# Sums of the softmax taken from two columns of ones in the value matrix, in place of accumulation on ScalarE

## The edit

The value matrix gets two more columns in the copy for tile 0: column 265 is one on the partitions of tile 0's keys and zero on the others, column 266 the other way round. The first of the two attention matmuls then gives, beside the unscaled result of tile 0, the sums of exponentials of both tiles. The exponentials on ScalarE no longer accumulate their sums, the reciprocal on VectorE reads the two sums from PSUM, and it stands just before the residual sum in the same step. The semaphore of the attention matmuls now counts each of the two.

```diff
--- before.py
+++ after.py
@@ -150,7 +150,7 @@
         a_sb = tmp("a_sb", [P, KD, B, KG])
         c_sb = tmp("c_sb", [P, B * KEYS])
 
-        v_sb = tmp("v_sb", [P, B, 2, XW])
+        v_sb = tmp("v_sb", [P, B, 2, XW + 2])
         wg_sb = tmp("wg_sb", [E, D])
         wg_mean = tmp("wg_mean", [E, 2])
         wg_mid = tmp("wg_mid", [E, D])
@@ -167,7 +167,6 @@
         score = tmp("score", [P, 2, 2, KEYS])
         nmax = tmp("nmax", [P, 2, 2])
         prob = tmp("prob", [P, 2, 2, KEYS])
-        psum_row = tmp("psum_row", [P, 2, 2])
         pinv = tmp("pinv", [P, 2, 2])
         pT = tmp("pT", [P, 2, P])
         x1 = tmp("x1", [P, X1, 2, RW])
@@ -424,7 +423,7 @@
             for start, stop in ((0, 48), (48, 80), (80, 104)):
                 pool.dma_start(out[T + start:T + stop, :], zeros[start:stop, 0:D]).then_inc(y_added, 16)
             pool.memset(a_sb[:, :, :, KG - 1:KG], -float(D) ** -1.5).then_inc(mean_col_made, 1)
-            pool.memset(v_sb[:], 0.0).then_inc(values_zeroed, 1)
+            pool.memset(v_sb[:, :, :, 0:XW], 0.0).then_inc(values_zeroed, 1)
             pool.wait_ge(consts, n)
 
             def routing_constants(part):
@@ -613,7 +612,7 @@
                     p = s - 3
                     act.wait_ge(pT_made, p + 1)
                     if p > 1:
-                        act.wait_ge(att_made, p - 1)
+                        act.wait_ge(att_made, 2 * (p - 1))
                     act.copy(pT[:, p % 2], ps_pT).then_inc(pT_copied, 1)
                 if due(s, 1):
 
@@ -640,9 +639,8 @@
                     act.wait_ge(score_scaled, p + 1)
                     if p > 1:
                         act.wait_ge(pT_made, p - 1)
-                        act.wait_ge(pinv_made, p - 1)
                     for t in range(2):
-                        ins = act.activation(prob[:, r, t], score[:, r, t], ACT.Exp, bias=nmax[:, r, t:t + 1], accum_out=psum_row[:, r, t:t + 1])
+                        ins = act.activation(prob[:, r, t], score[:, r, t], ACT.Exp, bias=nmax[:, r, t:t + 1])
                     ins.then_inc(probs_made, 1)
                 if due(s, 4):
                     p = s - 4
@@ -786,6 +784,9 @@
             dve.memset(wk_sb[CR:P, 1, :], 0.0).then_inc(padded, 1)
             dve.memset(wv_sb[CR:P, 1, :], 0.0).then_inc(padded, 1)
             dve.memset(wgT[:, :, E:EW], -float(D) ** -1.5).then_inc(padded, 1)
+            for t in range(2):
+                dve.memset(v_sb[t * KEYS:(t + 1) * KEYS, :, 0, XW + t], 1.0)
+                dve.memset(v_sb[(1 - t) * KEYS:(2 - t) * KEYS, :, 0, XW + t], 0.0)
             dve.memset(x1[:, :, :, XW + 1:RW], 0.0)
             dve.memset(zeros_bf[:], 0.0).then_inc(zeroed, 1)
             dve.memset(gathered[:], 0.0).then_inc(gathered_zeroed, 1)
@@ -848,7 +849,7 @@
                 for b in (2 * two, 2 * two + 1):
                     made = slice(b % 2 * KEYS, (b % 2 + 1) * KEYS)
                     for t in range(2):
-                        dve.tensor_tensor(v_sb[t * KEYS:(t + 1) * KEYS, b, t], bank[5 + 2 * two][made, 0:XW], bv_sb[made], ALU.add).then_inc(values_made, 1)
+                        dve.tensor_tensor(v_sb[t * KEYS:(t + 1) * KEYS, b, t, 0:XW], bank[5 + 2 * two][made, 0:XW], bv_sb[made], ALU.add).then_inc(values_made, 1)
 
 
             n = 0
@@ -961,7 +962,9 @@
 
                     p = s - 4
                     r = p % 2
-                    dve.wait_ge(att_made, p + 1)
+                    dve.wait_ge(att_made, 2 * p + 1)
+                    dve.reciprocal(pinv[:, r], ps_att[0][:, XW:XW + 2]).then_inc(pinv_made, 1)
+                    dve.wait_ge(att_made, 2 * p + 2)
                     dve.wait_ge(xg_copied, p + 1)
                     dve.wait_ge(pinv_made, p + 1)
                     dve.wait_ge(x1_stored[p % X1], 16 * (2 * (p // X1) + 1))
@@ -970,10 +973,6 @@
                         ins = dve.scalar_tensor_tensor(out=x1[:, p % X1, t, 0:XW], in0=ps_att[t][:, 0:XW], scalar=pinv[:, r, t:t + 1],
                                                        in1=x_sb[:, p % XR, t], op0=ALU.mult, op1=ALU.add)
                     ins.then_inc(x1_made, 1)
-                if due(s, 3):
-                    p = s - 3
-                    dve.wait_ge(probs_made, p + 1)
-                    dve.reciprocal(pinv[:, p % 2], psum_row[:, p % 2]).then_inc(pinv_made, 1)
                 if due(s, 2):
 
                     p = s - 2
@@ -1272,9 +1271,8 @@
                     pe.wait_ge(pT_copied, p + 1)
                     pe.wait_ge(x1_made, p)
                     pe.wait_ge(values_made, 4 * (p // PB // 2 + 1))
-                    for t in range(2):
-                        ins = pe.matmul(ps_att[t][:, 0:XW], pT[:, p % 2, :], v_sb[:, p // PB, t], start=True, stop=True)
-                    ins.then_inc(att_made, 1)
+                    pe.matmul(ps_att[0][:, 0:XW + 2], pT[:, p % 2, :], v_sb[:, p // PB, 0], start=True, stop=True).then_inc(att_made, 1)
+                    pe.matmul(ps_att[1][:, 0:XW], pT[:, p % 2, :], v_sb[:, p // PB, 1, 0:XW], start=True, stop=True).then_inc(att_made, 1)
                 if s == 0:
                     key_biases()
                     value_weights()
```

## What the kernel has to compute

```python
# x: (4, 1024, 256), ctx: (4, 64, 192), all fp32
query = jnp.einsum('bqi,ih->bqh', layernorm(x), Wq) + bq
key = jnp.einsum('bkt,th->bkh', ctx, Wk) + bk
value = jnp.einsum('bkt,th->bkh', ctx, Wv) + bv
scores = jnp.einsum('bqh,bkh->bqk', query, key) / sqrt(256)
weights = jax.nn.softmax(scores, axis=-1)
x = x + jnp.einsum('bqk,bkh->bqh', weights, value)
...
x = x + moe(layernorm(x), ...)
```

## Baseline

| | before |
|---|---|
| Median of 3 runs (lowest to highest) | 527.46 us (526.78 to 529.58) |
| Time of the profiled execution | 527.03 us |
| Its span | 525.3 us |
| Mean granted TensorE clock | 0.968 |
| TensorE matmuls busy | 490.9 us (93%) |
| VectorE busy | 311.7 us (59%) |
| ScalarE busy | 288.3 us (55%) |
| GpSimd busy | 259.2 us (49%) |

### Profiler output for the unedited kernel

One profiled execution on the slowest core, in us unless ns is written; L12 is line 12 of the kernel. 1 busy time (PEld: TensorE's weight loads), 2 busy tenths in 40 slices (PEclk: granted clock), 3 DMA queues, 4 the chain that ended last, 5 costly groups with the idle time before them and its releaser, 6 DMA issues. The chain is left out here.

```text
span 525.3 us, 9863 instructions
## 1 busy us (share of the span) xinstructions
PE 490.9 (93%) x3422; PEld 469.4 (89%) x3424; DVE 311.7 (59%) x845; ACT 288.3 (55%) x721; POOL 259.2 (49%) x310
## 2 busy tenths in 40 slices
PE   6987976999999999999999999999999999999990
PEld 4876854799999999999999999999999999999990
DVE  7568888476556664666466545665575556553440
ACT  3699993364645464645565555654655455534330
POOL 8456663644542645354454544464554465533332
PEclk9999975899999999999999999999999999999996
DMA  5867542261551255234434343444345233321221
GB/s 165 297 207 188 185 137 75 77 229 23 130 127 32 40 137 119 51 71 105 120 56 121 66 113 60 122 89 87 54 121 128 36 65 54 57 32 15 31 32 14
DMA packets 46322, 50.80 MB, mean 97 GB/s; under 512 B 10676, under 2 KB 42028, under 8 KB 46272
## 3 DMA queue, kind: packets, MB, share of 16 engines
q0 software_dynamic: 15040, 18.33, 21.4%
q1 hardware_dynamic: 29872, 31.32, 18.9%
q10 hardware_dynamic: 1360, 0.53, 0.4%
HBM read 32.41 MB, written 17.73 MB: 95 GB/s over the span
## 5 line engine op out<-in xcount | busy, mean ns | idle before, releaser
L562 POOL DMA_INDIRECT out_dram<-y_out,unit_token x72 | 120.9, 1679 | 189.0 <-issue 118.6
L696 ACT ACTIVATE h_f<-bank,b1T 128x384 f32<-128x384 f32 (+1 forms) x192 | 104.6, 554 | 100.2 <-PE bank L1360 99.4
L1091 DVE CAST h_hi<-h_f 128x384 fp32r<-128x384 f32 (+1 forms) x192 | 70.0, 365 | 149.4 <-ACT h_f L696 147.2
L1356 PE MATMUL bank<-in_hi,w_hi 128*128 128x384 f32 (+1 forms) x384 | 126.2, 329 | 0.1
L1360 PE MATMUL bank<-in_lo,w_hi 128*128 128x384 f32 (+1 forms) x384 | 125.3, 326 | 0.0
L1357 PE MATMUL bank<-in_hi,w_lo 128*128 128x384 f32 (+1 forms) x384 | 125.1, 326 | 0.0
L1379 PE MATMUL bank<-w_hi,h_hi 128*128 128x256 f32 (+1 forms) x432 | 123.1, 285 | 0.1
L1380 PE MATMUL bank<-w_lo,h_hi 128*128 128x256 f32 (+1 forms) x432 | 121.6, 282 | 0.0
L1381 PE MATMUL bank<-w_hi,h_lo 128*128 128x256 f32 (+1 forms) x432 | 121.6, 282 | 0.0
L1096 DVE TENSOR_TENSOR h_lo<-h_f,h_hi 128x384 fp32r<-128x384 f32 (+1 forms) x192 | 99.6, 523 | 0.0
L719 ACT ACTIVATE y_out<-y_sum,gate_of 128x256 f32<-128x256 f32 (+1 forms) x72 | 35.4, 508 | 85.4 <-issue 57.2
(11 more groups left out here) (175 smaller groups left out, 679.9 us busy)
## 6 DMA issues: line engine op xcount, KB each, us to landing
w_raw<-in_L_ffn_W_dram SPq DMA_DIRECT2D x16, 1024.0 KB, 6.0
out_dram<-x SPq DMA_DIRECT2D x16, 256.0 KB
rows_scratch<-x SPq DMA_DIRECT2D x16, 256.0 KB
x_sb<-in_x_dram SPq DMA_DIRECT2D x15, 256.0 KB, 3.1
out_dram<-y_out,unit_token POOLq DMA_INDIRECT x72, 3.9
b_wide<-in_L_ffn_b_dram SPq DMA_DIRECT2D x8, 128.0 KB, 3.0
gathered<-rows_scratch,unit_token POOLq DMA_INDIRECT x63, 2.9
wq_sb<-in_L_xattn_Wq_dram ACTq DMA_DIRECT2D x1, 256.0 KB, 3.5
```

The lines of the kernel that those rows point to most:

```text
L562: pool.indirect_dma_start(out[:, :], bass.IndirectOffsetOnAxis(ap=unit_token[0:n_rows, u, j:j + 1], axis=0), y_out[0:n_rows, u % 2, j, :], ...
L696: act.activation(h_f32[:, chunk % 3, 0:N], ps_up[chunk % 3][:, 0:N], ACT.Gelu, bias=cols(b1T, HC * e + c, 1)).then_inc(gelu_made, 1)
L1091: dve.tensor_copy(h_hi[u % 2][:, c, 0:N], h_f32[:, chunk % 3, 0:N]).then_inc(h_hi_made, 1)
L1356: pe.matmul(to, w1_hi[par][:, k, cut], hi, start=(k == 0), stop=False)
```

## Measured

The kernel needs nearly the same time, 0.31% more.

| | before | after |
|---|---|---|
| Median (lowest to highest), 22 runs each | 527.09 us (526.57 to 530.08) | 529.25 us (527.83 to 530.26) |
| Ratio to before, 95% interval | | 1.0031 (1.0021 to 1.0041) |
| Time of the profiled execution | 527.03 us | 530.26 us |
| Its span | 525.3 us | 528.3 us |
| Residual sum of pair 0 / 5 / 15 starts at | 22.76 / 42.67 / 80.75 us | 22.34 / 42.45 / 83.37 us |

What follows compares the result with a forecast made beforehand. The prediction took ScalarE to set the pace in most of the attention stage. A gain of 2.2 us less 0.3 us of loss gave 1.9 us, from 527.5 to 525.6 us, with a range of 522.8 to 528.6 us.

Steps and rivals of the forecast that it cites:

- 2.2 us of gain: ScalarE, attention stage: removed accumulator reads at about 0.09 us each, two per step in some 12 of 16 steps, save 2.2 us.
- 0.3 us of loss: VectorE, attention stage: the reciprocal moved right before the residual sum was charged 0.3 us in all.
- time lost in the attention stage reaches the end: Attention stage, about 20 to 82 us: everything behind it waits for it, so time won there reaches the end almost whole.
- nine sums are delayed by 0.15 us plus the wait for the result, mostly into ScalarE's backlog; 0.3 us in all: VectorE, nine steps without a matmul wait: the reciprocal delays the residual sum, mostly into ScalarE's backlog; 0.3 us charged in all.
- the reciprocal did run under the second matmul: VectorE, seven steps: it waits for attention matmuls anyway, 6.3 us in all, so the 0.15 us reciprocal can hide there.
- ScalarE sets the pace in 12 of 16 steps, so its reads are worth 2.2 us: Attention stage: ScalarE has no slack in some 12 of 16 steps, so removing two reads in each saves 2.2 us.
- Each read was sized right: ScalarE exponentials: an accumulator read costs about 0.09 us, not the 0.22 us of its record, because records overlap.
- The prediction's way to the slower side: Attention matmul, reciprocal, sum, square set the step and TensorE's clock falls before 72 us: about 530.5 us; slower case 0.12.

## Afterwards

### Why the prediction was wrong

The prediction said 525.6 us, by 2.2 us of gain less 0.3 us of loss; the kernel took 529.25 us. Both terms failed, that of the loss more. What it had right is that time lost in the attention stage reaches the end: in the profiled execution 2.62 us at the last residual sum, 3.0 us in the span.

Pair n below is the n-th pair of token tiles, of 16; its residual sum is the operation that writes x from the attention's result.

**The main cause is the place of the reciprocal on VectorE.** With the reciprocal moved to right before the residual sum, and the sums of exponentials still accumulated on ScalarE, the kernel took 529.95 us against 527.05 us, ratio 1.0052: 2.9 us lost by that move alone. With the whole change, but the reciprocal issued earlier in the eight steps with routing work, it took 526.77 us against 526.95 us, ratio 0.9996. VectorE in the same routing step, first before:

```profile
65.26 0.45 DVE L919 TENSOR_TENSOR tokens_hot<-tile_hot,token_no 128x576 f16<-128x576 f16 x1
65.63 0.89 DVE L970 SCALAR_TENSOR_TENSOR x<-bank,pinv,x_sb 128x265 f32<-128x265 f32 x2
66.44 0.15 DVE L976 RECIPROCAL pinv<-psum_row 128x2 f32<-128x2 f32 x1
66.51 0.45 DVE L987 SCALAR_TENSOR_TENSOR score<-bank,rstd,c_sb 128x64 f32<-128x64 f32 x2
```

and after:

```profile
66.83 0.45 DVE L920 TENSOR_TENSOR tokens_hot<-tile_hot,token_no 128x576 f16<-128x576 f16 x1
67.20 0.16 DVE L966 RECIPROCAL pinv<-bank 128x2 f32<-128x2 f32 x1
67.55 0.90 DVE L973 SCALAR_TENSOR_TENSOR x<-bank,pinv,x_sb 128x265 f32<-128x265 f32 x2 [0.19 <-issue]
68.36 0.46 DVE L986 SCALAR_TENSOR_TENSOR score<-bank,rstd,c_sb 128x64 f32<-128x64 f32 x2
```

Before, the reciprocal's result was used a step later, and the next operation started 0.07 us behind it. After, the next operation is the one that needs its result: it starts 0.35 us behind, 0.16 us of reciprocal and 0.19 us idle. The way through VectorE gets 0.28 us longer.

0.35 us is not the price of every such pair. The gates of the experts have a reciprocal too; in the trace before, the operation that waits for its result starts 0.21 us behind it:

```profile
62.17 0.17 DVE L945 RECIPROCAL ginv<-gsum 128x4 f32<-128x4 f32 x1
62.38 0.19 DVE L953 TENSOR_TENSOR x<-gexp,ginv 128x32 f32<-128x32 f32 x1
```

Why the residual sum starts later than that is open. In the program five waits stand between its reciprocal and it, two of them behind the one for the reciprocal, and two waits in the case of the gates; no run changed them.

The Trainium skill (VectorE: DVE Perf Modes, The DRAIN you can't avoid) says that a read of what the operation before has just written needs a semaphore or one operation between the two, and that eight copies in a row took the same time with a semaphore behind each as with one behind the last, so that the semaphore cost nothing extra. The first is how the kernel is built, and the operation between them is what the version with the earlier reciprocal uses; no run here leaves both out. The second does not hold for these short operations: 0.35 us with the wait against 0.08 us with independent work behind the reciprocal, and with the gates' reciprocal 0.21 against 0.11 us; here the measurement decides.

**The step "nine sums are delayed by 0.15 us plus the wait for the result, mostly into ScalarE's backlog; 0.3 us in all".** The event was right and its number not: this term was too small, and the delays were not absorbed as it had them. One such sum costs 0.28 us or more, and most of the delays add up. In the trace with the reciprocal moved alone, whose clock is at 1.00 from 42 to 74 us, the ten pairs from 5 to 15 took 39.92 us against 38.08 us: 1.84 us, plus 0.28 us at pair 5. Nearly all of it falls on six of the nine sums that VectorE came to late (pairs 5, 7, 8, 11, 12 and 15, 0.28 to 0.44 us each). The other three (pairs 1, 9 and 13) cost next to nothing, at most 0.08 us. Where VectorE waited for the matmul (pairs 0, 2, 3, 4, 6, 10 and 14), the reciprocal did run under the second matmul and cost nothing, as the prediction said.

**The step "ScalarE sets the pace in 12 of 16 steps, so its reads are worth 2.2 us".** Each read was sized right, two exponentials went from 0.67 to 0.48 us. But an engine that is busy all the time does not have to be the one that paces. With the reads alone taken away the kernel took 526.06 us against 527.05 us, ratio 0.9977: 1.0 us, of which the trace shows 0.68 us by pair 5 and 0.17 us over the ten pairs behind it. From 50 to 60 us of the trace before, VectorE is busy for 8.96 of 10 us, much of it chains of small routing operations that wait for one another, and the next residual sum stands behind them in its order:

```profile
57.04 0.22 DVE L888 TENSOR_REDUCE choice<-same 128x8 f32<-128x64 f32 x1
57.30 0.23 DVE L889 TENSOR_TENSOR hot<-first_slot,choice 128x64 bf16<-128x64 f32 x1
57.56 0.19 DVE L953 TENSOR_TENSOR x<-gexp,ginv 128x32 f32<-128x32 f32 x1
57.77 0.90 DVE L970 SCALAR_TENSOR_TENSOR x<-bank,pinv,x_sb 128x265 f32<-128x265 f32 x2
```

ScalarE ran full beside it, but little waited for it.

**The clock.** The prediction's way to the slower side combined a longer chain with an earlier fall of the clock, for 530.5 us. The first half of it is what happened; the final fall, near 72 us before, even came later. In the profiled execution of after there is a dip besides. TensorE is through with its early work at about 41.75 us and waits for the sum; timeline of TensorE, then two windows:

```profile
41.15 0.60 PE L1261 MATMUL bank<-ident,x_sb 128*128 128x128 f32 x4
43.41 0.61 PE L1270 MATMUL bank<-zeros_bf 128*128 128x256 bf16 x4 [1.66 <-DVE x L973]
43.85 1.06 PE L1274 MATMUL bank<-v_sb,pT 128*128 128x267 f32 x2
...
42.00:44.00 2.00, 0.59 (x5) 0.56 (x6) 1.77 (x7) 1.61 (x7) 1.69 (x6) 0.97 0.16 16
44.00:46.00 2.00, 2.00 (x8) 1.39 (x7) 0.39 (x3) 1.75 (x8) 0.90 (x4) 0.50 0.72 203
```

Before, that idle stretch was 1.02 us and the clock stayed at 1.00. It was 1.40 us with the reads alone taken away and 1.29 us with the reciprocal moved alone, both at 1.00. After, it is 1.66 us, the clock falls to 0.50 (1.2 GHz), and the two attention matmuls of pair 6 take 1.06 and 1.09 us; in another execution of the same kernel, they take 0.62 and 0.61 us, as TensorE had idled 1.67 us there and kept 1.00. It has a dip of its own some 15 us earlier, behind an idle stretch of 1.81 us, and the profiled execution of after has the same 1.81 us there without a dip. The Trainium skill (TensorE: Matmul & The Clock Gate, What's actually happening) says that the activity monitor runs freely and does not start with the kernel, and that the number of matmuls at the lower clock therefore changes from run to run of one kernel. If that is so, the same stretch can lower the clock in one execution and not in the next; both places in the two traces agree with that.

The account of the trace of after, at the sum of pair 15, against before: 0.48 us won by pair 4 (36.89 against 37.37 us), 0.26 us lost at pair 5, where the reciprocal stands in the way, 1.55 us from there to pair 15 (measured in the execution without the dip at this place), and 1.29 us for the dip (40.92 less 39.63 us). That gives 2.62 us, and the sum starts 2.62 us later (83.37 against 80.75 us). The execution without the dip at 44 us shows that not every run pays for it. What it costs in the median of 22, 2.2 us above before, is not shown: matmuls of zeros put into the idle stretch, which shortened it to 1.02 us, left the median at 529.26 us. Nor is the cost of the two columns by themselves: with the reciprocal issued earlier, they and the gain from the reads together come out at 0.2 us below before, where the reads alone gave 1.0 us. Also open is 0.4 us (with the move alone: 0.7 us) that these traces lose behind the table of slots, in the experts.

### What to carry to other kernels

Before work is moved off a fully busy engine, ask what the other engines find behind their own queues once it is faster: follow the operation that ends the step, here the residual sum, and see what stands ahead of it in its engine's order. A small operation whose result the next instruction of the same engine needs costs its run and the wait (0.35 us here, 0.21 us in another pair of this kernel); put it ahead of an independent operation and it costs about 0.1 us. Read that price from the trace, for the pair at hand. When sums come with the matmul's result they also come late, so look for the slot of the follow-up before making the trade.

### What the runs showed of the hardware that was not expected

- A 128x2 reciprocal on VectorE occupies it for 0.07 to 0.08 us when independent work follows, though its record says 0.15 to 0.16 us, and for 0.35 us when the residual sum behind it waits for its semaphore. A 128x4 reciprocal in the same kernel held up the operation that waited for it by 0.21 us only, and an independent one by 0.11 us.
- The read of ScalarE's accumulator has a record of 0.19 to 0.22 us, but taking two of them away shortened a pair of exponentials by 0.19 us in all, so 0.1 us each.
- The same idle stretch of TensorE (1.66 and 1.67 us) was followed by a clock of 0.50 in one execution and of 1.00 in another of the same kernel; the lower clock cost that execution 1.29 us over two steps. An idle stretch of 1.81 us, some 15 us earlier, went the other way round in the same two executions.
